# Local attention: the rows' turn before the turns of queries and keys in TensorE's round

### Which function is being tuned?

```python
h = shift_token(x)                     # half of the features from the token before
q, k, v = split(h @ wqkv, 3)           # 8 heads of 64
q, k = l2norm(q) * qs, l2norm(k) * ksc
q, k = rotary_xpos(q, k)               # x*cos*scale + rotate_half(x)*sin*scale
o = local_attention(q, k, v)           # windows of 64 queries, this window's and the last one's keys
x = x + o @ wo
```

### Which lines change?

In the order of TensorE's steps `turn` moves from behind `qkT` to in front of it. The orders of the other engines' rounds stay: ScalarE copies `qkT`'s first half, then `pv`, then the turn; VectorE copies `qkT`'s second half, then takes the shares' reciprocal, then copies the turn.

```diff
-                            for what, n in rounds(("scores", 4), ("pT", 5), ("v", 0), ("out", 6), ("pv", 5), ("qkT", 3),
-                                                  ("turn", 0), ("proj", 0)):
+                            for what, n in rounds(("scores", 4), ("pT", 5), ("v", 0), ("out", 6), ("pv", 5), ("turn", 0),
+                                                  ("qkT", 3), ("proj", 0)):
```

### Where does the old version spend its time?

One profiled execution on the slowest core, in us unless ns is written; L12 is line 12 of the kernel. 1 busy time (PEld: TensorE's weight loads), 2 busy tenths in 40 slices (PEclk: granted clock), 3 DMA queues, 4 the chain that ended last, 5 costly groups with the idle time before them and its releaser, 6 DMA issues. The chain is left out here.

```text
span 3942.2 us, 53823 instructions
## 1 busy us (share of the span) xinstructions
PE 3313.1 (84%) x20197; PEld 1461.9 (37%) x20197; DVE 2653.6 (67%) x4256; ACT 2496.6 (63%) x4197; POOL 1412.3 (36%) x1418
## 2 busy tenths in 40 slices
PE   7999899999977877788777898889878999676776
PEld 4665222222211111111111566456654466323333
DVE  5235899999756656666566777477766423478887
ACT  2212787778889989899997676367643423325554
POOL 0530682010120120010000897189720443308886
PEclk9999999999989989989998999899998999888887
DMA  4131231011111101110100111011102021480001
GB/s 139 39 72 39 54 54 36 18 34 18 29 36 21 17 17 17 21 29 1 17 1 23 27 40 35 21 27 37 38 25 67 29 72 41 65 99 0 1 18 26
DMA packets 139705, 137.36 MB, mean 35 GB/s; under 512 B 41864, under 2 KB 104372, under 8 KB 139444
## 3 DMA queue, kind: packets, MB, share of 16 engines
q1 hardware_dynamic: 130420, 115.94, 13.5%
q0 software_dynamic: 8192, 16.79, 1.8%
q10 hardware_dynamic: 832, 1.18, 0.2%
HBM read 64.90 MB, written 33.82 MB: 25 GB/s over the span
## 5 line engine op out<-in xcount | busy, mean ns | idle before, releaser
L689 ACT ACTIVATE t<-PS 128x1536 f32<-128x1536 f32 (+1 forms) x704 | 931.8, 1436 | 63.3 <-PE PS L512 61.9
L512 PE MATMUL PS<-t 50*128 50x512 bf16 (+2 forms) x3072 | 737.8, 402 | 161.4 <-ACT t L689 117.1
L840 DVE TENSOR_TENSOR t<-t 128x1536 f32<-128x1536 f32 (+1 forms) x352 | 580.6, 1718 | 111.6 <-ACT t L689 111.5
L747 DVE TENSOR_REDUCE t<-PS 128x1 f32<-128x1024 f32 x512 | 602.8, 1218 | 46.4 <-PE PS L504 39.6
L669 ACT ACTIVATE t<-PS 128x512 f32<-128x512 f32 x1024 | 529.5, 607 | 128.7 <-PE PS L512 128.1
L606 PE MATMUL PS<-t 128*9 128x512 f32 x4096 | 560.4, 620 | 4.7 <-DVE t L840 2.6
L512 PEld LDWEIGHTS PS<-t 50*128 50x128 bf16 (+2 forms) x3072 | 153.9, 95 | 846.1 <-ACT t L689 418.9
L2008 POOL TENSOR_TENSOR t<-t 128x512 f32<-128x512 f32 x128 | 160.0, 1270 | 555.1 <-ACT t L1870 553.7
L504 PE MATMUL PS<-t 48*128 48x512 bf16 x1024 | 339.8, 388 | 7.1 <-DVE t L747 5.2
L1326 POOL DMA_INDIRECT scr<-t x128 | 126.5, 988 | 299.9 <-DVE t L1317 137.1
L1897 ACT ACTIVATE t<-PS,t 128x128 f32<-128x128 f32 x512 | 179.8, 378 | 24.0 <-DVE t L1969 24.0
(11 more groups left out here) (384 smaller groups left out, 6237.7 us busy)
## 6 DMA issues: line engine op xcount, KB each, us to landing
t<-scr SPq DMA_DIRECT2D x384, 64.0 KB
t<-t SPq DMA_DIRECT2D x128, 128.0 KB, 2.3
scr<-t SPq DMA_DIRECT2D x96, 128.0 KB, 1.8
t<-t SPq DMA_DIRECT2D x16, 512.0 KB, 11.7
scr<-t SPq DMA_DIRECT2D x2, 2560.0 KB
t<-scr SPq DMA_DIRECT2D x16, 320.0 KB, 3.8
scr<-t SPq DMA_DIRECT2D x16, 320.0 KB, 2.6
t<-t SPq DMA_DIRECT2D x68, 32.0 KB, 2.0
```

The lines of the kernel that those rows point to most:

```text
L512: return e.op.matmul(PS[:, bk, :], Kx[p // 4 % 2][lo:lo + rows, j, kb * 128:kb * 128 + 128], Qx[p // 4 % 2][lo:lo + rows, j, hf * 512:hf * ...
L689: e.op.activation(dst, PS[:, bk:bk + nu, :], ACT.Sigmoid if gated(p, ps) else ACT.Exp, scale=S8).then_inc(*(AC if ps else PW).up((what, *i)))
L747: e.op.tensor_reduce(MX[p % 2][:, side, qc:qc + 1], PS[:, b0:b0 + 2, :].rearrange("p a n -> p (a n)"), AX, ALU.max).then_inc(*DV.up(("max" ...
L840: e.op.tensor_tensor(o, o, SGM[(11 * p + t) % 4][:, 0:nu, :], ALU.mult).then_inc(*DG.up((p, t)))
```

### How fast was the old version?

| what | value |
|---|---|
| time, median of 3 runs | 3946.7 us (3938.46 to 3957.23) |
| profiled execution, its own time | 3944.04 us |
| its span | 3942.2 us |
| TensorE busy over the span | 3313.1 us (84%) |
| VectorE / ScalarE / GpSimd busy | 2653.6 / 2496.6 / 1412.3 us |
| first and last turn of rows (line 1765) | 2147.6 to 2760.7 us |
| granted TensorE clock, 2200 to 2400 us (first inner layer) | 1.00 |
| granted TensorE clock, 2550 to 2750 us (second inner layer) | 0.95 |

### What was predicted before the run?

GpSimd was taken to set the pace, so what counted was when the projection leaves TensorE in a turn's round. Ten rounds of +0.2 us gave +2 us of 3946.7: 3949 us, range 3938 to 3962 us.

### Faster or slower?

About level: a run takes 0.20% more time than it did.

| | before | after |
|---|---|---|
| first comparison, median of 20 runs | 3946.71 us (3938.46 to 3957.23) | 3956.66 us (3944.38 to 3967.85) |
| ratio, 95% interval | | 1.0020 (1.0011 to 1.0030) |
| two later comparisons of the same two kernels | 3951.69 and 3951.92 us | 3951.01 and 3952.87 us |
| ratios there | | 1.0002 (0.9991 to 1.0013) and 1.0000 (0.9989 to 1.0012) |
| span of the profiled execution of the first comparison | 3942.2 us | 3957.8 us |

The first comparison reads +10 us; two more of the same two kernels read about nothing. The traces say how much of the 10 us can belong to the change.

A forecast was written before the change was run, and what follows sets the result against it.

The forecast's parts named there:

- The wait for the copy of the weighted values: TensorE's turn waited about 0.87 us in ten rounds for this copy; predicted to pass to queries' and keys' second half.
- the prediction's way to a faster end: In rounds with a turn, evictions leave earlier and the projection catches up wholly: ten rounds of 1.41 us, about 3933 us.
- The turn delays the first half of queries and keys: Rest of the turn's 0.49 us issue on TensorE delays first half, copies and projection by about 0.15 to 0.3 us.
- GpSimd's multiplication by the shares: GpSimd's shares, after the keys' copy falling 1.6 us later, end near 2263.3 us, about where the sine products begin.
- The sum is ten times 0.2 us: Ten rounds with a turn, each 0.2 us longer, add 2 us to 3946.7 us.

### Why the prediction held its range and missed the collision

The prediction was 3949 us, +2 us, with 0.93 for a change of under 0.5% either way and a range of 3938 to 3962 us. The first comparison gave 3956.66 us for 3946.71 us (ratio 1.0020, interval 1.0011 to 1.0030), two repeats of it 1.0002 (0.9991 to 1.0013) and 1.0000 (0.9989 to 1.0012). That 3956.66 us fell into the range is owed to the width of the range: a sum of 2 us cannot be told from nothing by these times, and only the lengths of the rounds in the traces judge its terms.

- *The wait for the copy of the weighted values isn't removed but handed on, and the projection still follows that copy by one group of four transposes.* Right. The turn had waited 17.4 us for it in 20 records; after the change the second half of queries and keys waits 25.6 us in 20, longer as it comes up for its bank 0.28 us earlier in the round and the copy ends 0.12 us later. So the prediction's way to a faster end, in which the projection catches up the whole 1.41 us of a turn's round, did not come about.
- *The turn delays the first half of queries and keys and what follows by 0.15 to 0.3 us.* Right in kind, a little under its range in size: a round with a turn took 9.88 to 9.89 us instead of 9.76 to 9.77, 0.12 us more. The first half started 0.21 us later in its round and the projection 0.13 us. The next round took about 8.40 us instead of 8.36; with VectorE's clamp of the sums of squares left out, these 0.04 us went and the 0.12 us stayed.
- *GpSimd's multiplication by the shares ends about where its sine products begin anyway.* Right: it ended at 2267.26 us (2265.36 + 1.90), and the sine products started at 2267.29 us.
- *The sum is ten times 0.2 us.* This is the step that failed: it followed the delay through TensorE, ScalarE, the keys' copy and GpSimd and put VectorE's work behind that copy at nothing. VectorE's copy of the turn and its sums of squares hang on the same late half, and its clamp behind them (a floor under the sums, 0.18 us alone) now starts within 10 ns of GpSimd's sine product. In three profiles of the changed kernel three, one and none of the ten clamps lost that race, took 1.30 us instead of 0.18, and made the next round 9.37 us instead of 8.36, 1.01 us each. With one small reduction put ahead of the clamp, so that it always comes second, all ten rounds took 9.36 to 9.38 us and the kernel 17 us more than the kernel before (ratio 1.0038, interval 1.0024 to 1.0052).
- *A gain that the prediction did not have either:* in the first round of each pass that has a turn beside queries and keys, no weighted values are in flight yet, and the round fell from 10.44 us to 10.03 us, in one profile to 9.83 us, at a clock of 0.83 to 0.84. Where it fell to 8.34 us, the clock was 0.98; with the old order and the clamp left out it took 8.77 us at 0.96, so that most of this larger fall is the clock.

So the main cause, outright: the change moves one wait from the turn to the half behind it and removes none. Inside the two passes that costs 0.12 us a turn, 0.04 us more in the next round, 1.01 us at each chance collision, and gains 0.4 to 0.6 us where a pass starts. Together the passes took 670.4, 666.3 and 668.1 us in three profiles, beside 667.5 and 667.6 us in two of the kernel before. That is shown, and it is nearly nothing.

It does not make the 10 us of the first comparison. Of the 15.6 us between its two profiled spans 12.7 us lie outside the passes, 6.2 of them ahead of the first instruction whose place changed. The kernel before alone differs from itself by as much: 2153.7 and 2166.0 us for the same work ahead. The traces show what goes with it: TensorE's time at the lower of its two clock levels (1.2 and 2.4 GHz). Outside the passes the profile of the changed kernel had 29.7 us more of it than that of the kernel before; at half speed that is worth up to 15 us, an estimate from these two traces. Over 29 executions of the kernel before, the correlation of time and mean granted clock was -0.83 (3945.86 us at 0.928, 3958.11 us at 0.921).

What stays open is why the lower level lasts longer in some executions, and whether a few us of the part behind the passes belong to the change. That part took 1127.5, 1122.8 and 1127.2 us in three profiles of the changed kernel, 1121.0 and 1121.2 us in two of the kernel before, but also 1127.2 us in the kernel before without its clamp, whose rounds are unchanged. Its time at the lower level was 289 to 290 us in the two shortest, 296 us in the 1122.8 and 302 to 320 us in the three of 1127. The two repeats leave room for 5 us at most (upper ends 1.0013 and 1.0012).

### What carries over to other kernels?

Moving a step ahead of one that waits moves the wait too when both draw buffers from one rotation: see which step gets the buffer that is late, and whether the work between that copy and the step that counts has become shorter. Then follow the new times on every engine, also those that had slack: two instructions that never met may now start together. And where a change is worth a few microseconds of thousands, compare the stage's own rounds, which here repeat to 0.02 us in the full pipeline, and time the kernel before against itself and look at its clock, before the total is explained.

### What did the hardware show?

The clamp is a VectorE operation on 128x32 fp32 numbers in SBUF, with one input and a scalar; alone it takes 0.18 us. Where the two come together in the three profiles of the changed kernel, it starts 0 to 7 ns behind a GpSimd product with SBUF inputs by the records. Where it starts 0 to 5 ns behind, it still takes 0.18 us, and the product 1.32 to 1.33 us instead of 1.27. In the four cases of 6 or 7 ns it takes 1.30 us and ends 0.04 us behind the product. So a difference of a few nanoseconds decides, and it falls differently from round to round in one execution. The same clamp in the plain rounds takes 0.86 us and ends with the multiplication by the shares, where it costs nothing. A reduction on VectorE (0.17 us), started in the same microsecond as the product, isn't held up.

The Trainium skill, "SBUF — State Buffer", section "Who interferes with whom", says that VectorE and GpSimd share a pair of ports which whoever issues first holds for the whole instruction while the other blocks, that a one-input tensor_scalar can need it, and that a tensor_reduce on this chip doesn't. The traces agree as to who is held up and for how long: 1.30 us for the clamp that lost, 0.17 us for the reduction in the same place. Which of the two issued first in a near tie their recorded starts do not show, as the clamp that went through also starts at or behind the product.

The other surprise is how far work that no edit touched differs between executions: in the eight profiles the stages ahead of the passes ended at 2153.7 to 2154.0 us (three), 2159.9 to 2160.2 us (three) and 2166.0 to 2166.2 us (two). TensorE's time at the lower clock level ahead of the passes went with it, 201 to 208 us, 219 to 232 us and 239 to 266 us. The mean clock of a whole execution, 0.920 to 0.929, hides this in part: both 2154.0 and 2166.0 us occur at 0.925.
